# Routed adapter products moved from GpSimd to VectorE, and a sum over chunks made of three additions

### Which function is being tuned?

```python
x = x + tanh(g_xattn) * xattn(layernorm(x), ctx, ctx)     # softmax attention, output projection
h = layernorm(x)
vecs   = einsum('arh,bsh->bsar', A, h)
routes = one_hot(top_k(norm(vecs, axis=-1), 4)).sum(-2) / 4
v      = einsum('bsa,bsar->bsr', routes, vecs)
delta  = einsum('bsa,ajr,bsr->bsj', routes, B, v)
x = x + tanh(g_ffn) * (h @ W.T + bias + delta)
```

### What does the change do?

Both pairs of products run on VectorE: `u_hi` as soon as `v_hi` is there, then `v_lo`, then `u_lo`. GpSimd has none of them. The reduce over the eight chunks becomes three additions, of four chunks, two chunks and one chunk, each behind a wait for the one before (`settle`); the first two write into `vecs`. The last step has no such sum, before and after.

```diff
--- before.py
+++ after.py
@@ -199,7 +199,7 @@
 
             yT_lo_ready=2, maxed=32, norms_taken=1, routed=1, stat_step=10, q_step=8, k_step=5, q_roped=2, k_roped=1, picked=4,
             vsum_ready=1, sums_taken=2, norm_step=4, quotient_ready=2, o_lo_ready=2, v_lo_ready=1, u_hi_ready=2, q_lo_ready=2, k_lo_ready=1,
-            x1_ready=2, y_step=4, rms_ready=1, var_ready=2, y_ready=2, out_ready=2, route_step=5,
+            x1_ready=2, y_step=4, rms_ready=1, var_ready=2, y_ready=2, out_ready=2, route_step=5, sum_step=2,
 
             biased=1, masked=8, rooted=1, y_rooted=2, u_lo_ready=2)
         ONCE = ("const_loaded", "trig_loaded", "expand_loaded", "vectors_loaded", "gates_loaded", "w_hi_done",
@@ -893,8 +893,12 @@
                 if not add:
                     return
                 wait(dve, "picked", f)
-                dve.tensor_reduce(ssqT[:, :], vecs[:, :, :].rearrange("p j t -> p t j"), AX.X, ALU.add
-                                  ).then_inc(S["vsum_ready"], 1)
+                did, settle = chain(dve, "sum_step", f)
+                did(dve.tensor_tensor(vecs[:, 0:4, :], vecs[:, 0:4, :], vecs[:, 4:8, :], ALU.add))
+                settle()
+                did(dve.tensor_tensor(vecs[:, 0:2, :], vecs[:, 0:2, :], vecs[:, 2:4, :], ALU.add))
+                settle()
+                dve.tensor_tensor(ssqT[:, :], vecs[:, 0, :], vecs[:, 1, :], ALU.add).then_inc(S["vsum_ready"], 1)
 
             sums = scratch[:, 0, :]
 
@@ -930,14 +934,14 @@
                 dve.tensor_tensor(v_lo[:, :], bank("vsum", 0)[:, 0:SEQ], v_hi[:, :].bitcast(F32), ALU.subtract
                                   ).then_inc(S["v_lo_ready"], 1)
 
-            def spread_v(f, b):
+            def spread_v(f, b, to, of, ready):
                 if b is not None:
                     wait(dve, "pv_done", b)
                 for k in range(2):
                     js = slice(4 * k, 4 * k + 4)
-                    dve.tensor_tensor(u_hi[:, js, :], spread[:, js, :],
-                                      v_hi[:, :].bitcast(F32).unsqueeze(1).broadcast_to([P, 4, SEQ]), ALU.mult
-                                      ).then_inc(S["u_hi_ready"], 1)
+                    dve.tensor_tensor(to[:, js, :], spread[:, js, :],
+                                      of[:, :].bitcast(F32).unsqueeze(1).broadcast_to([P, 4, SEQ]), ALU.mult
+                                      ).then_inc(S[ready], 1)
 
             def low_queries(n, t):
                 cols = slice(t * P, (t + 1) * P)
@@ -1034,12 +1038,14 @@
                 if "N" in here and "F" in here:
                     low_queries(n, 0)
                     low_queries(n, 1)
-                if "F" in here:
-                    v_low(f)
                 if "A" in here:
                     quotient_lo(i, 1)
                 if "F" in here:
-                    spread_v(f, i if "A" in here else None)
+                    wait(dve, "v_hi_ready", f)
+                    spread_v(f, i if "A" in here else None, u_hi, v_hi, "u_hi_ready")
+                    v_low(f)
+                    wait(dve, "v_lo_ready", f)
+                    spread_v(f, None, u_lo, v_lo, "u_lo_ready")
                 if here == "NX":
                     dve.wait_ge(S["gated"], 1)
                     dve.tensor_scalar(gated_bias[:, :], gated_bias[:, :], gates[:, 1:2], None, ALU.mult
@@ -1110,15 +1116,6 @@
                 if here == "ANX":
                     for c in range(len(stage), len(W_PIECES)):
                         split_lo(pool, c)
-                if "F" in here:
-                    wait(pool, "v_lo_ready", f)
-                    if "A" in here:
-                        wait(pool, "pv_done", i)
-                    for k in range(2):
-                        js = slice(4 * k, 4 * k + 4)
-                        pool.tensor_tensor(u_lo[:, js, :], spread[:, js, :],
-                                           v_lo[:, :].bitcast(F32).unsqueeze(1).broadcast_to([P, 4, SEQ]), ALU.mult
-                                           ).then_inc(S["u_lo_ready"], 1)
                 if "A" in here:
                     for t in range(TILES):
                         wait(pool, "var_ready", i, t + 1)
```

### What did one profiled run look like?

One profiled execution on the slowest core, in us unless ns is written; L12 is line 12 of the kernel. 1 busy time (PEld: TensorE's weight loads), 2 busy tenths in 40 slices (PEclk: granted clock), 3 DMA queues, 4 the chain that ended last, 5 costly groups with the idle time before them and its releaser, 6 DMA issues.

```text
span 507.5 us, 8482 instructions
## 1 busy us (share of the span) xinstructions
PE 439.4 (87%) x2678; PEld 329.1 (65%) x2678; DVE 402.5 (79%) x1099; ACT 152.7 (30%) x295; POOL 154.2 (30%) x144
## 2 busy tenths in 40 slices
PE   0256759997999899998999799998999799989987
PEld 0152239845886479745984589646975598458855
DVE  6979979689996989698987989698969963795061
ACT  0534511460136202540227102720145013610320
POOL 4466532124304412215204411323212420430131
PEclk9999897999999999999999999999999999999999
DMA  7684352104311252105301341115200431001001
GB/s 221 278 204 179 102 135 66 54 2 101 107 42 52 49 126 72 53 0 129 109 19 44 76 126 46 53 32 122 96 1 1 111 98 44 1 1 41 2 1 41
DMA packets 23445, 38.59 MB, mean 76 GB/s; under 512 B 4672, under 2 KB 11968, under 8 KB 23424
## 3 DMA queue, kind: packets, MB, share of 16 engines
q1 hardware_dynamic: 21888, 33.74, 24.2%
q10 hardware_dynamic: 1152, 4.19, 2.1%
q0 software_dynamic: 384, 0.39, 0.3%
HBM read 18.25 MB, written 4.19 MB: 44 GB/s over the span
## 4 chain that ended last, share of the span: by engine, by line
PE 55%; DVE 28%; issue 9%; ACT 4%; DMA 2%; SPq 2%; DVEq 0%; POOL 0%; ACTq 0%
PE acc L416 22%; PE bank L416 18%; DVE u_hi L938 9%; PE bank L442 6%; PE bank L536 3%; ACT probs L689 3%; DVE vecs L892 3%; DVE scratch L907 2%; DVE o_lo L925 2%; PE bank L467 2%; PE bank L427 2%; DVE vecs L945 1%; SPq L225 1%; DMA vecs<-in_kw 1%; DVE roped L833 1%
## 5 line engine op out<-in xcount | busy, mean ns | idle before, releaser
L861 DVE CUSTOM_DVE_ANT_0 probs<-bank,const 128x128 f32<-128x128 f32 (+1 forms) x256 | 74.6, 352 | 11.3 <-PE bank L442 9.5
L1107 POOL TENSOR_SCALAR_AFFINE_SELECT probs<-probs 128x512 f32<-128x512 f32 x64 | 43.8, 710 | 130.5 <-ACT probs L689 130.4
L1119 POOL TENSOR_TENSOR u_lo<-spread,v_lo 128x1024 fp32r<-128x1024 bf16 x16 | 44.2, 2785 | 81.7 <-DVE v_lo L930 81.7
L689 ACT ACTIVATE probs<-bank 128x512 f32<-128x512 f32 x96 | 51.0, 681 | 25.1 <-PE bank L503 25.1
L713 ACT ACTIVATE probs<-bank 128x512 f32<-128x512 f32 x32 | 19.1, 597 | 118.2 <-PE bank L416 118.2
L416 PE MATMUL acc<-w_b_hi,u_hi 128*128 128x512 f32 x128 | 36.9, 409 | 18.5 <-DVE u_hi L938 18.5
L442 PE MATMUL bank<-k_stack,q_stack 96*128 96x256 f32 x256 | 41.1, 307 | 7.5 <-PEq L438 6.2
L938 DVE TENSOR_TENSOR u_hi<-spread,v_hi 128x1024 fp32r<-128x1024 bf16 x16 | 46.3, 2932 | 0.0
L442 PEld LDWEIGHTS bank<-k_stack,q_stack 96*128 96x128 f32 x256 | 37.1, 209 | 9.9 <-PEq L438 6.9
L416 PE MATMUL bank<-yT_hi,w_a_hi 128*128 128x256 f32 x256 | 41.9, 287 | 0.0
L416 PE MATMUL bank<-yT_hi,w_a_lo 128*128 128x256 f32 x256 | 41.5, 285 | 0.0
(11 more groups left out here) (127 smaller groups left out, 828.5 us busy)
## 6 DMA issues: line engine op xcount, KB each, us to landing
q_stack<-vecs SPq DMA_DIRECT2D x96, 128.0 KB, 2.4
x_next<-in_x SPq DMA_DIRECT2D x8, 512.0 KB, 3.5
x_res<-in_x SPq DMA_DIRECT2D x8, 512.0 KB, 3.5
out<-x_out SPq DMA_DIRECT2D x16, 256.0 KB, 2.0
k_stack<-roped SPq DMA_DIRECT2D x84, 32.0 KB, 1.9
probs<-in_weights ACTq DMA_DIRECT2D x3, 512.0 KB, 8.5
ctx_next<-in_ctx SPq DMA_DIRECT2D x8, 128.0 KB, 3.3
in_yT<-in_weights ACTq DMA_DIRECT2D x2, 512.0 KB, 6.7
```

The lines of the kernel that those rows point to most:

```text
L689: nc.scalar.activation(to, bank("st", u)[:, :], ACT.Exp).then_inc(S["exp_done"], 1)
L861: dve.tensor_tensor_reduce(slot, ps[:, k * SEQ:k * SEQ + keys], mask[:, 2 * P - keys:2 * P], 1.0, LOWEST, ALU.add, ALU.max, maxima[:, t * ...
L1107: pool.affine_select(out=block_, in_=block_, compare_op=ALU.is_ge, fill=0.0, base=0, pattern=[[0, GROUP], [1, P]], channel_multiplier=-1). ...
L1119: pool.tensor_tensor(u_lo[:, js, :], spread[:, js, :], v_lo[:, :].bitcast(F32).unsqueeze(1).broadcast_to([P, 4, SEQ]), ALU.mult).then_inc( ...
```

### How long did it take before?

| | |
|---|---|
| time, median of 3 runs | 509.8 us (509.05 to 510.23) |
| span of the profiled execution | 507.5 us |
| PE busy | 439.4 us (87%) |
| DVE busy | 402.5 us (79%) |
| ACT busy | 152.7 us (30%) |
| POOL busy | 154.2 us (30%) |
| chain that ended last | PE 55%, DVE 28%, issue 9%, ACT 4% |

### What was expected?

VectorE was taken to bound the iteration, with TensorE waiting. Seven iterations at 2.7 us (19 us) and about 1.5 us in the last batch, 20 us at most, less 1 to 2 us for waits, gave 491 us, range 486 to 499.

### Faster or slower?

Faster: a run takes 3.2% less time than it did.

The changed kernel took 493.54 us in the median of four runs (493.17 to 493.82), the kernel before 509.43 us (508.9 to 510.23, four runs). The ratio of the two is 0.9682, with a 95% interval of 0.9666 to 0.9697: 15.9 us less. The profiled execution was itself timed at 493.81 us, with a span of 492.1 us against 507.5 us before, so the profile shows the same gain, 15.4 us.

What follows compares the result with a forecast made beforehand.

Steps and rivals of the forecast that it cites:

- the gap between 3178 and 1212 ns: High products on VectorE: median 3178 ns against 1212 ns at the least, read as VectorE and GpSimd hindering each other.
- the way it named to the other side: High products: 3178 ns is their own price, four take 12.7 us, about 540 us in all; slower had chance 0.03.
- Its sum for the products: VectorE's four products with v_lo: some 5.3 us instead of 6.7 us, 1.2 us saved after two new waits.
- the term that was mis-sized: Reduce over chunks, 3896 ns, becomes additions of 1.25, 0.69 and 0.42 us, about 2.4 with waits: 1.5 us saved.
- milder loss: Additions beside GpSimd's masking of the probabilities: if slowed as the products were, some 500 us; no chance of its own.
- both savings: VectorE's chain: savings from products and additions both reach the residual that follows, 2.7 us earlier.
- TensorE's waits for the two high halves: TensorE stands still 1.54 us and 0.99 us before the halves of u_hi; both waits were to vanish.
- The claimed 2.7 us per iteration: Residual after the sum over chunks: 2.7 us earlier in each of seven iterations, 19 us in all.
- forecast at 1.5: Last batch, which has no reduce over chunks: about 1.5 us saved.
- the 1 to 2 us taken off for waits elsewhere: Whole kernel: 1 to 2 us deducted from the at most 20 us saved, for waits that surface elsewhere.

### Why was the prediction right, and where its sum was off?

**The main cause.** About 12 of the 15.9 us come from VectorE's high products no longer running beside GpSimd's low ones, and most of the other 4 from the additions: with all products on VectorE and the reduce kept, the kernel took 497.5 us. A product of 1024 elements took 3178 ns on VectorE beside GpSimd and takes 1219 ns without it, so all four products on VectorE (4.7 us, and 0.4 us for `v_lo` between) last less than the two high ones did before (6.3 us). That it is the running side by side and not the place of the work is shown by a kernel in which only VectorE's order was changed, the high products first and GpSimd's low ones after them: its high products took 1218 ns, and the kernel 500.3 us. Its cycle from one reduce to the next was 54.13 us, against 54.10 us with all products on VectorE and 55.63 us before.

**What the hindrance is.** The single instructions of one iteration before show the two engines taking turns (start and duration in us):

```profile
283.97 2.45 POOL L1119 TENSOR_TENSOR u_lo<-spread,v_lo 128x1024 fp32r<-128x1024 bf16 x1 [9.32 <-DVE v_lo L930]
...
284.31 3.19 DVE L938 TENSOR_TENSOR u_hi<-spread,v_hi 128x1024 fp32r<-128x1024 bf16 x1
...
286.38 3.14 POOL L1119 TENSOR_TENSOR u_lo<-spread,v_lo 128x1024 fp32r<-128x1024 bf16 x1
...
287.43 3.18 DVE L938 TENSOR_TENSOR u_hi<-spread,v_hi 128x1024 fp32r<-128x1024 bf16 x1
```

They end at 286.42, 287.50, 289.52 and 290.61 us. VectorE's products end 1.08 and 1.09 us after GpSimd's, and GpSimd's second ends 2.02 us after VectorE's first. Apart from each other they take 1.22 and 2.16 us, so each seems to do nearly all of its work only after the other engine's instruction has ended. Four in turn would be 2 x 1.22 + 2 x 2.16 = 6.8 us, and 6.6 were measured from the first start to the last end. Sharing the products saved nothing: VectorE's pair took nearly as long as the work of both engines together.

**The size of the hindrance.** The prediction read the gap between 3178 and 1212 ns in the rows of one line as two engines hindering each other. That step was right, and the way it named to the other side (3178 ns as the product's own price, 540 us) is out. (By its own 5 us in each of seven iterations that would have been nearer 545 us.) Its sum for the products, 1.2 us saved per iteration on VectorE, was a little small: the cycle became 1.53 us shorter by the products alone. It had put the four products and `v_lo` at 5.3 us and the new waits on top; the whole stretch took 5.1 us, since two products in a row take 2.35 us.

**The additions.** This is the term that was mis-sized. The prediction priced them from a product of 512 elements that ran with little beside it, 1.25, 0.69 and 0.42 us, and so counted 1.5 us saved against the reduce's 3.9 us. They took 1.54, 1.00 and 0.73 us, 3.3 us with the waits, and shortened the cycle by 0.45 us; alone they gave 2.9 us. With GpSimd's masks cut to 8 of 128 columns the additions took 1.23, 0.69 and 0.43 us, as priced, and were worth 9.8 us against the reduce (482.25 against 492.02 us). The very mechanism by which the products gained took 0.9 us a cycle from the additions. The single instructions of one iteration after:

```profile
266.24 1.01 POOL L1113 TENSOR_SCALAR_AFFINE_SELECT probs<-probs 128x512 f32<-128x512 f32 x1 [2.18 <-ACT probs L689]
...
266.79 1.53 DVE L897 TENSOR_TENSOR vecs<-vecs 128x1024 f32<-128x1024 f32 x1
...
267.22 1.60 POOL L1113 TENSOR_SCALAR_AFFINE_SELECT probs<-probs 128x512 f32<-128x512 f32 x1
...
268.36 1.00 DVE L899 TENSOR_TENSOR vecs<-vecs 128x512 f32<-128x512 f32 x1
...
268.78 1.08 POOL L1113 TENSOR_SCALAR_AFFINE_SELECT probs<-probs 128x512 f32<-128x512 f32 x1
...
269.40 0.73 DVE L901 TENSOR_TENSOR ssqT<-vecs 128x256 f32<-128x256 f32 x1
```

The same turns: each addition starts while a mask is under way and ends 1.07, 0.54 and 0.27 us after it. So each pays for what is left of one mask of 0.63 us, 0.31 us whatever its own size, where a product paid for most of a GpSimd product of 2.16 us. The prediction named this as its milder loss, if the additions were slowed as the products were, and left it out of the likeliest case. Its 500 us for that has no sum behind it: at the products' factor of 2.6 the additions would last 6.2 us, 2.3 us longer than the reduce, and with the 1.2 us saved by the products the kernel would be slower than before, at some 516 us. The loss came, but it is no factor: the additions were slowed by a quarter, a half and three quarters.

**The masks pay too.** Beside the additions the three masks took 3.62 us in all instead of 2.25 us beside the reduce, and TensorE's attention matmuls now wait 0.77 us for them. That is why GpSimd's busy time fell by less than the products it gave away. This delay did not reach the end: TensorE still waits 1.37 us for VectorE further on, and with the masks cut short, when the wait for them was gone, the cycle fell by 0.92 us, no more than the 0.93 us by which the additions became shorter.

**Where the saving went.** The prediction's claim that both savings reach the residual and the next step was right: counted from the start of the sum, the residual starts 2.10 us earlier and the next scores 2.09 us earlier. TensorE's waits for the two high halves, 1.5 and 1.0 us, vanished as forecast, and waits of 0.8 us for the masks and 1.4 us for the second normalised residual took their place. The claimed 2.7 us per iteration was 1.98 us. Behind the start of the last sum over chunks there were 68.4 us before and 64.7 after, 3.7 us less: 2.1 up to VectorE's first instruction on the folded `v` of the last batch (50.8 and 48.7 us), and 1.6 from there to the end (17.6 and 16.0 us), which was forecast at 1.5. 6 x 1.98 + 3.7 = 15.6 us, less 0.2 by which the first sum starts later, are the 15.4 us between the spans. The forecast of 491 us asked for 2.5 us more than came, because the additions missed 1.05 us a cycle (7.4 us in seven); the products' extra 0.3 us a cycle (2.3 us) and the 1 to 2 us taken off for waits elsewhere made up for about half of it. So the mechanism of the forecast was right, and that its number was so close is in part luck: errors of opposite sign.

**A rule that fits.** The Trainium skill, page "SBUF — State Buffer", section "Who interferes with whom", says that GpSimd's ports to SBUF are VectorE's second pair, that a VectorE instruction with two SBUF inputs contends with a GpSimd instruction that reads SBUF, and that `tensor_reduce` on trn2 never contends. No run here shows the ports themselves. The traces agree with the other two: products and additions with two SBUF inputs are slowed beside GpSimd's products and masks (3178 against 1219 ns; 1535 against 1225 ns), and the reduce hardly differs (3899 ns beside full masks, 3850 beside short ones), while a mask beside it takes its usual 0.63 us. The page also says that an instruction with at most one SBUF tensor as input does not contend outside the two-port modes, those in which VectorE takes both pairs of ports for one tensor. The traces agree in two places. In the kernel with the changed order the residual's statistics, with one SBUF tensor as input, ran wholly beside GpSimd's low products and took their usual 0.69 us, and GpSimd's pair took 4.26 us, against 4.25 us in the last batch, where VectorE stood idle; and the residual's multiply-add, which takes its other tensor from PSUM, took its usual 0.74 us although GpSimd's product began in the middle of it.

### What carries over to other kernels?

Where VectorE and GpSimd both work on SBUF, compare the shortest and the median duration of one line before asking which engine has time to spare: if the same form takes 1.2 us in one place and 3.2 us in another, running the two parts one after the other can be worth more than sharing them, and a change of order alone may already give most of it. Look then at the single instructions on both engines: where each ends just after the other's, they take turns, and splitting the work over the two saves nothing. Price an instruction that replaces another by what will run beside it, not by its best duration, and add what is left of the GpSimd instruction ahead of it, not a factor; one that reads a single tensor may be slow but undisturbed, and its faster replacement with two inputs may bring only a third of the difference. Ask also what stands behind a long GpSimd instruction in its own queue: in the kernel where the order alone was changed, a square root of 0.55 us that stood behind the low products made VectorE wait 3.1 us.

### What did the runs show of the hardware?

The hindrance is mutual and depends on the kind of instruction: GpSimd's product took 2838 ns in the median beside VectorE's and 2158 ns without, and a mask 642 ns in the median but up to 1603 ns in the changed kernel, where the additions run beside three of them; in the kernel before none took over 1080 ns. Splitting two halves of a job over two engines can take longer than one engine doing both: from the first start to the last end 6.6 us for two and two side by side, 5.1 us for four and `v_lo` on VectorE alone. The same price is still paid elsewhere in the changed kernel, in two products of 256 elements each, beside GpSimd's addition of the bias and alone:

```profile
296.35 2.68 POOL L1104 TENSOR_TENSOR x_out<-x_res,gated_bias 128x1024 f32<-128x1024 f32 x1 [3.89 <-DMA out<-x_out]
...
296.80 2.51 DVE L825 TENSOR_TENSOR scratch<-scratch,q_sin 128x256 f32<-128x256 f32 x1
...
296.80 2.84 DVE L825 TENSOR_TENSOR scratch<-scratch,q_sin 128x256 f32<-128x256 f32 x2
```

```profile
254.94 0.76 DVE L825 TENSOR_TENSOR scratch<-scratch,q_sin 128x256 f32<-128x256 f32 x2
```

It is the first of the two that pays: it takes 2.51 us and ends at 299.31 us, 0.28 us after GpSimd's addition. Whether those 2.1 us a cycle reach the end was not tried.
